# Pair loads of 32 rows in place of 34, with the rows of ones loaded apart

## The diff under test

The scratch keeps 32 rows per head; one block of two rows of ones is kept apart. A pair's second load of each q and k (the one that repeats the scratch from the stack's row 16 on) covers 32 rows in place of 34. The rows of ones go to the three k buffers once each. The q rows for the shift are no longer loaded with zeros, so the max pass contracts 48 rows; the transposed scores contract 50 as before.

```diff
-MEMORY_ROWS = 2 * DH0 + 2
+MEMORY_ROWS = 2 * DH0
...
+        rope_scratch["ones"] = nc.dram_tensor("ones_stack", (2, T), F32, kind="Internal").ap()
...
             sp.dma_start(dst[top:top + DH0, :].bitcast(F32), src[hi:hi + DH0, :]).then_inc(loaded, 16)
-            sp.dma_start(dst[top + DH0:top + STACK_ROWS, :].bitcast(F32), src).then_inc(loaded, 16)
+            sp.dma_start(dst[top + DH0:top + QK_ROWS, :].bitcast(F32), src).then_inc(loaded, 16)
+
+
+def load_ones(sp, ones, k, loaded):
+
+    for h in range(2):
+        row = h * STACK + QK_ROWS
+        sp.dma_start(k[row:row + 2, :].bitcast(F32), ones).then_inc(loaded, 16)
...
-    STORES = 4 * 2 + 2
+    STORES = 4 * 2
...
-            sp.dma_start(rope_scratch["k"][:, 2 * DH0:MEMORY_ROWS, :], d["ones"]).then_inc(stored, 16)
-            sp.dma_start(rope_scratch["q"][:, 2 * DH0:MEMORY_ROWS, :], d["zeros"]).then_inc(stored, 16)
+            sp.dma_start(rope_scratch["ones"], d["ones"]).then_inc(ones_stored, 16)
+            sp.wait_ge(ones_stored, 16)
+            load_ones(sp, rope_scratch["ones"], k_buf[0], early["pair_in"][0])
...
                 load_pair(sp, rope_scratch, pair, q_buf[pair], k_buf[pair], pair_in[pair])
+                load_ones(sp, rope_scratch["ones"], k_buf[pair], pair_in[pair])
...
-                        pe.wait_ge(pair_in[p % NB], (p // NB + 1) * PAIR_LOADS)
+                        pe.wait_ge(pair_in[p % NB], (p // NB + 1) * PAIR_LOADS + ONES_LOADS)
...
-                        last = nc.tensor.matmul(out, q[rows(h), i * P:(i + 1) * P], k[rows(h), low:low + w], start=True,
+                        last = nc.tensor.matmul(out, q[rows(h, QK_ROWS), i * P:(i + 1) * P], k[rows(h, QK_ROWS), low:low + w], start=True,
...
-                            last = nc.tensor.matmul(out, k[rows(h), j * P:(j + 1) * P], q[rows(h), first:end],
+                            last = nc.tensor.matmul(out, k[rows(h, STACK_ROWS), j * P:(j + 1) * P], q[rows(h, STACK_ROWS), first:end],
```

More of the change, by code:

```diff
@@ L49 @@
 SCALE0 = DH0 ** -0.5
-PAIR_LOADS = 8 * 16
+PAIR_LOADS, ONES_LOADS = 8 * 16, 2 * 16
 HI_ROW = {"q": 0, "k": DH0}
-MEMORY_ROWS = 2 * DH0 + 2
+MEMORY_ROWS = 2 * DH0
 CORES = 8
@@ L291, in project_layer0 @@
     hid_lo_done = sem("hid_lo_done")
-    stored = sem("stored")
+    stored, ones_stored = sem("stored"), sem("ones_stored")
     STEPS = 3
     NU = NC * UT
-    STORES = 4 * 2 + 2
+    STORES = 4 * 2
     with nc.Block() as block:
@@ L825, in _, with rows @@
         def _(pe):
-            def rows(h):
-                return slice(h * STACK, h * STACK + STACK_ROWS)
+            def rows(h, count):
+                return slice(h * STACK, h * STACK + count)
             def masked(outs, transposed, last):
@@ L1868, in _constants @@
         "ident": eye, "halves": halves, "own_mask": own_mask,
-        "ones": np.ones((H0, 2, T), f32), "zeros": np.zeros((H0, 2, T), f32),
+        "ones": np.ones((2, T), f32),
         "cos0": c0, "sin0": s0, "cos1": c1, "sin1": s1,
```

## The program it belongs to

```python
Qr, Kr = _rope(Qh, cos, sin), _rope(Kh, cos, sin)
scores = jnp.einsum('bhqd,bhkd->bhqk', Qr, Kr) * DH ** (-0.5)
scores = jnp.where(causal, jnp.finfo(scores.dtype).min, scores)
pattern = jax.nn.softmax(scores, axis=-1)
heads = jnp.einsum('bhqk,bhkd->bqhd', pattern, Vh).reshape(b, t, d)
return heads @ Wo.T
```

## Where the time went without the edit

| | us |
|---|---|
| median of 3 runs (476.73 to 497.5) | 477.9 |
| the profiled execution, its time | 477.01 |
| span of its slowest core, core 5 | 475.0 |
| spans of the eight cores | 466.3 to 475.0 |
| TensorE busy | 403.5 (85%) |
| VectorE busy | 292.1 (62%) |
| ScalarE busy | 188.1 (40%) |
| DMA queue of the kernel's transfers, share of 16 engines' span | 25.1% |

### Its profile

How to read it: one execution, slowest core, us unless ns; L and a number is a source line. 1 busy time by engine, 2 the same in 40 slices (tenths; PEclk the granted TensorE clock), 3 DMA queues, 4 the chain that set the end, 5 groups by cost and what they waited for, 6 DMA issues and landing times. The chain is left out here.

```text
span 475.0 us, 6709 instructions; the slowest of 8 cores (466.3 to 475.0 us)
## 1 busy us (share of the span) xinstructions
PE 403.5 (85%) x2576; PEld 276.7 (58%) x2576; DVE 292.1 (62%) x567; ACT 188.1 (40%) x341; POOL 58.7 (12%) x48
## 2 busy tenths in 40 slices
PE   0779729899998887997897965687999999999996
PEld 0569628766445435444455754454768777667764
DVE  3779935575775647655016878996973883522532
ACT  1346601264654536546522451353236236322121
POOL 0345004500000000000001044240300310000000
PEclk9998959955997989797699995998999999999999
DMA  7916422101111021100002932122122012400372
GB/s 204 317 48 191 160 76 96 45 1 53 34 57 49 31 65 24 49 3 3 0 1 87 345 122 72 57 67 66 39 74 90 0 44 90 140 26 0 107 262 74
DMA packets 13022, 38.82 MB, mean 82 GB/s; under 512 B 2656, under 2 KB 4448, under 8 KB 12704
## 3 DMA queue, kind: packets, MB, share of 16 engines
q1 hardware_dynamic: 12992, 38.41, 25.1%
HBM read 33.82 MB, written 4.59 MB: 81 GB/s over the span
## 5 line engine op out<-in xcount | busy, mean ns | idle before, releaser
L780 DVE TENSOR_REDUCE b_maxes<-bank 128x2 f32<-128x1024 f32 (+2 forms) x96 | 88.5, 953 | 53.6 <-PE bank L835 38.6
L760 ACT ACTIVATE work<-bank 128x512 f32<-128x512 f32 x140 | 75.6, 597 | 68.7 <-PE bank L835 49.1
L1720 PE MATMUL bank<-xT_hi,spare 128*128 128x512 f32 x128 | 44.2, 413 | 10.0 <-DVE work L1564 9.5
L924 PE MATMUL bank<-work,v_all 128*32 128x512 f32 (+3 forms) x372 | 42.3, 571 | 0.3 <-DVE heads L811 0.3
L905 PE MATMUL bank<-xT_hi,xT_lo 50*128 50x512 f32 (+3 forms) x120 | 32.2, 466 | 8.6 <-DMA xT_hi<-b_shift_lo 5.7
L1720 PEld LDWEIGHTS bank<-xT_hi,spare 128*128 128x128 f32 x128 | 25.0, 195 | 16.4 <-issue 10.2
L853 PE MATMUL bank<-xT_lo,xT_hi 50*128 50x512 f32 (+3 forms) x120 | 31.4, 479 | 0.6 <-DVE b_maxes L780 0.4
L905 PEld LDWEIGHTS bank<-xT_hi,xT_lo 50*128 50x128 f32 x120 | 17.0, 215 | 23.2 <-ACT work L760 8.9
L1681 POOL TENSOR_TENSOR spare<-wk_raw,spare 128x1024 fp32r<-128x1024 f32 x4 | 9.4, 2361 | 167.3 <-ACT spare L1435 167.3
L835 PE MATMUL bank<-ident_bf,mask_bf 64*128 64x128 bf16 x256 | 28.4, 259 | 0.0
L1471 ACT COPY heads<-bank 128x512 f32<-128x512 f32 x16 | 9.4, 585 | 45.8 <-PE bank L1798 45.8
(11 more groups left out here) (188 smaller groups left out, 798.4 us busy)
## 6 DMA issues: line engine op xcount, KB each, us to landing
work<-in_gu SPq DMA_DIRECT2D x8, 768.0 KB, 4.5
work<-in_down SPq DMA_DIRECT2D x8, 384.0 KB, 3.4
wk_raw<-in_w_k SPq DMA_DIRECT2D x4, 512.0 KB, 8.2
work<-in_w_q SPq DMA_DIRECT2D x4, 512.0 KB, 9.1
work<-in_w_v SPq DMA_DIRECT2D x4, 512.0 KB, 3.5
work<-in_w_o SPq DMA_DIRECT2D x4, 512.0 KB, 3.8
xT_hi<-q_stack SPq DMA_DIRECT2D x10, 136.0 KB
xT_lo<-k_stack SPq DMA_DIRECT2D x10, 136.0 KB
```

Of the source, the lines that this page charges most:

```text
L760: nc.scalar.activation(probs(head, n), bank[:, E_BANK + t % 3, :], ACT.Exp, scale=SCALE0).then_inc(exped, 1)
L780: nc.vector.tensor_reduce(maxes[:, p % 2, c, :, i], bank[:, first:first + 2, 0:w], AX_X, ALU.max, negate=True).then_inc(maxed, 1)
L924: last = nc.tensor.matmul(bank[32 * h:32 * h + 32, O_BANK, first - c * CH:end - c * CH], v_all[:, j, g * GH + h, :], src, start=(j == 0), ...
L1720: last = nc.tensor.matmul(place(step, part), a[:, k, rows], b[:, k, cols], start=(k == 0 and n == 0), stop=(k == KT - 1 and n == 2))
```

## Forecast, written ahead of the run

The prediction took the kernel, where the change acts, as bound by pair 0's q and k loads: 477.9 - 5.4 = 472.5 us, taken as 472.3 for a little shift-row relief, range 468.8 to 476.5 us.

## Timing with the edit

The kernel now needs 1.1% less time.

The kernel after the change takes 0.9894 of the time of the kernel before, with a 95% interval of 0.9849 to 0.994. The executions behind the ratio took 472.39, 472.68 and 470.7 us, against 476.26, 476.73 and 477.9 us before. The profiled execution took 472.39 us; its slowest core, core 2, has a span of 470.4 us, and the eight cores lie between 459.1 and 470.4 us.

The account below looks back on a forecast made before the run.

Parts of the forecast that it names:

- a row count that does not divide over the engines: Pair 0's 34-row loads: spread over two of sixteen engines at 51 GB/s; 32 rows divide, so the pair takes 2.3 us.
- The wait ahead of pair 0: TensorE's idle time before the first scores: about 5.4 of 10.98 us owed to the loads alone, won by starting at 62.3 us.
- The clock: TensorE's granted clock at the first scores: the idle time left still takes it to 0.50, so nothing is won.
- the loads of later pairs are waited for by nobody: Loads after pair 0: nobody in the trace waits for them; everything behind the first scores moves up by 5.4 us.
- The relief of the shift rows: Shift rows: a little relief, taking the forecast from 472.5 to 472.3 us.
- The contraction: Max pass: two rows less stream the same columns and cost the same, so no gain.
- 32 rows stay on two engines: Rival for the loads: only 2 rows in 34 are saved, 0.6 us, giving 477.3 us; chance one in eight.
- the rows of ones would hold anything back: Slower case: their wait holds back rotated stores, or ones loads for pairs 1 and 2 delay TensorE; 481 us.

## Looking back

### Why the prediction was right, and where one of its steps missed

**The main cause.** The kernel became faster because the 34-row loads of q and k ran on two of the sixteen DMA engines (a DMA share of 0.13) and the 32-row loads run on all of them (1.06 while they were issued). TensorE had waited twice for this: for the loads of the first pair of heads, pair 0, and then for small transfers behind the loads of pairs 1 and 2. With the old kernel's 34-row loads merely cut into 32 and 2 rows, and nothing else changed, the ratio to the kernel before was 0.9855 (0.9817 to 0.9894); the whole change gave 0.9894 (0.9849 to 0.994). The forecast was 472.3 us, and the three executions that count took 470.7, 472.39 and 472.68 us.

**Why two engines.** The prediction read a DMA share of 0.13 and 51 GB/s as a row count that does not divide over the engines. This held: cutting pair 0's loads into 31 and 3 rows dropped the share to 0.07 with 27 GB/s and made the kernel slower, 485.92 us in one execution against a median of 476.82 us. The Trainium skill says the same on its page "DMA: Bandwidth & Descriptors", in the section "Why a DMA increments its semaphore by 16 and not by 1": a transfer uses the largest number of engines up to 16 that divides the slowest dimension of both its source and its destination, which is 2 for 34, 16 for 32 and 1 for 31. The shares of 0.13, 1.06 and 0.07 agree with it.

**The wait ahead of pair 0.** The prediction took 5.4 us from the start of the scores, down to the block's barrier. On the mean of the eight cores the start moved by 5.9 us, from 67.73 to 61.85 us, and TensorE's idle time on the slowest core fell from 10.98 to 5.45 us. The clock was forecast to give nothing back. TensorE was still idle before the start, and on core 2 the granted clock was 1.00 (2.4 GHz) until 62 us and 0.50 (1.2 GHz) for the next 6 us, under the first scores. From the first scores to the first shifted scores, without the wait between them, the kernels took 25.6 us before and 25.4 us after, on the mean of the cores.

**The step that missed.** The prediction said that the loads of later pairs are waited for by nobody, and let the whole 5.4 us pass through to the end on the strength of pair 0 alone. That is not what happens. With only pair 0's loads cut the scores began 5.7 us earlier, but the ratio was 0.9982 (0.9945 to 1.0019): TensorE then stood 2.6 to 4.1 us for the shift rows (the negated row maxima, written into q by transfers of 4 KB), issued behind the narrow loads of pairs 1 and 2. Nobody waited for those loads themselves; TensorE waited for what was queued behind them. With the loads of pairs 0, 1 and 2 cut, that wait was gone and layer 0 ended 6.4 us earlier; with those of pairs 1 to 7 cut and pair 0 left, the scores began 1.0 us later than before and layer 0 ended 0.3 us later. The change widens all loads, so both waits fell at once and the sum came out right for a reason that was half stated. The trace before did hold the hint: 1.02 us of waiting for a shift row at 94.42 us, and a DMA share of 0.13 to 0.17 up to 92 us. The Trainium skill, on its page "DMA: Bandwidth & Descriptors", section "Queues, rings and completion order", says that each DMA engine takes its descriptors in ring order. TensorE's wait for the shift rows, which ended as the narrow stretch ended, agrees with it.

**The relief of the shift rows.** The prediction allowed 0.2 us for it. The first shifted scores moved by 6.8 us where the first scores moved by 5.9, so about 1 us was won there; 0.8 us of it is the wait that is gone (0.54 to 1.35 us on the eight cores before).

**Luck in the number.** Of the 6.8 us won at the first shifted scores the changed kernel had 5.0 left at the end of layer 0 (262.96 to 257.93 us). The forecast had neither the larger gain nor the loss of 1.8 us behind it. That they nearly cancel is luck: the kernel with the loads merely cut kept 7.0 us, and took 469.49 to 470.75 us.

**The contraction.** The two rows less in the max pass were put at nothing. Alone they gave a ratio of 0.9992 (0.997 to 1.0013).

**The rivals.** That 32 rows stay on two engines was refuted by the profile after, with shares of 0.62 and 1.06 while the loads were issued. That the rows of ones would hold anything back was not seen: on core 2 the ones loads to the first buffer were issued at 23.94 us, the first rotated store only at 32.58 us, and on no core did the scores of a later pair wait for a load.

**What stays open.** The kernel with the loads merely cut ended layer 0 at 255.96 us, the changed kernel at 257.93 us, though both began the shifted scores at about 87.4 us. Two differences are in the traces. Between the shift rows of pairs 2 and 3 the changed kernel took 18.63 us on the mean of its cores, the others 18.06 to 18.09 us, and there TensorE waited longer for the shift rows of pair 2, on core 2 of the changed kernel and core 5 of the one with the loads cut:

```profile
124.71 0.50 PE L914 MATMUL bank<-xT_hi,xT_lo 50*128 50x512 f32 x2 [0.78 <-DMA xT_hi<-b_shift_lo]
```

```profile
122.26 0.50 PE L906 MATMUL bank<-xT_hi,xT_lo 50*128 50x512 f32 x2 [0.18 <-DMA xT_hi<-b_shift_lo]
```

And the granted clock from 87 to 255 us was 0.85 on the mean of the cores in the changed kernel and 0.87 in the other. With pair 0's loads alone cut it was 0.84 from 91 to 259 us, and that kernel too lost a further 1.0 us behind its first shifted scores. These are single profiles, the intervals of the two ratios overlap, and no run looked for the cause of either difference.

### What to carry to other kernels

Look at the row count of a transfer before its size: with 2 rows appended to 32 the large loads here ran on 2 engines in place of 16, and a flat DMA share of an eighth or a sixteenth while something waits is the sign of it. When a wait is about to be removed, follow the same queue further and ask which small transfer is issued behind it: here a wait of 0.5 to 1.4 us for the shift rows grew to 2.6 to 4.1 us when the scores alone moved up by 5.7 us. Cutting a load into a part whose rows divide over all sixteen engines and a small rest needed no change of layout and gave the full gain (ratio 0.9855).

### What the runs showed of the hardware that was not expected

One DMA engine moved about 25.5 GB/s of 4 KB rows (51 GB/s at a share of 0.13, 27 GB/s at 0.07), and with pair 0's loads cut into 31 and 3 rows TensorE was idle for 20.59 us where the 34-row loads left it idle for 10.98 us (slowest core of each). And TensorE waited 2.6 to 4.1 us for transfers of 4 KB behind others, at a DMA share of 0.12 to 0.14, which is two engines of sixteen.
